# Sixty of a hundred indirect scatters, issued chunk by chunk in the stage before

## What was changed

A helper issues one scatter. GpSimd's loop over the chunks of the z stage is unrolled; behind each copy of scores it waits for that copy and issues three scatters. In chunk t these are the scatters of blocks 3t to 3t + 2, whose scores have then been copied. The look-up stage keeps the last 40.

```diff
+SOON = 3
...
+        def jump_scatter(pool, b):
+
+            pool.indirect_dma_start(jump, bass.IndirectOffsetOnAxis(ap=jump_at[:, b:b + 1], axis=0),
+                                    q_node[:, 1, b:b + 1], None).then_inc(jumps_set, 16)
...
                     pool.sem_inc(q_set, UNROLL)
-                    with pool.Fori(0, chunks // UNROLL) as i:
-                        for u in range(UNROLL):
-                            t = i * UNROLL + u
-
-                            pool.wait_ge(z_set, t + 3)
-                            alone(pool)
-                            pool.tensor_copy(q_node[:, :, bass.ds(t * CH, CH)],
-                                             z_out[:, u, :, D:Q].rearrange("p k q -> p q k")).then_inc(q_set, 1)
+                    for t in range(chunks):
+
+                        pool.wait_ge(z_set, t + 3)
+                        pool.tensor_copy(q_node[:, :, t * CH:(t + 1) * CH],
+                                         z_out[:, t % UNROLL, :, D:Q].rearrange("p k q -> p q k")).then_inc(q_set, 1)
+                        pool.wait_ge(q_set, t + (UNROLL + 1))
+                        for b in range(t * SOON, (t + 1) * SOON):
+                            jump_scatter(pool, b)
...
                     pool.iota(high_row[:, :], [[1, HI]], 0, 0, allow_small_or_imprecise_dtypes=True).then_inc(look_const, 1)
-                    for b in range(x_blocks):
-                        pool.indirect_dma_start(jump, bass.IndirectOffsetOnAxis(ap=jump_at[:, b:b + 1], axis=0),
-                                                q_node[:, 1, b:b + 1], None).then_inc(jumps_set, 16)
+                    for b in range(chunks * SOON, x_blocks):
+                        jump_scatter(pool, b)
```

## The computation

```python
h = relu(layernorm(x))
z_node = h @ Wn.T                       # 12500 x 128
a_src, a_dst, a_e = Wa[0, :d], Wa[0, d:2*d], Wa[0, 2*d:]
logits = z_node[src] @ a_src + z_node[dst] @ a_dst + z_edge @ a_e
e = leaky_relu(logits, 0.2)
alpha = softmax of e over the edges of one destination
out = x + segment_sum(alpha[:, None] * z_node[src], dst)
```

## Where the time went without the edit

| | us |
|---|---|
| median of 3 runs | 4894.37 |
| lowest, highest | 4890.46, 4896.33 |
| profiled execution, its own time | 4899.31 |
| its span in the trace | 4897.7 |
| TensorE busy | 3577.7 |
| VectorE busy | 3589.6 |
| ScalarE busy | 1103.7 |
| GpSimd busy | 3012.3 |

### Its profile

How to read it: one execution, slowest core, us unless ns; L and a number is a source line. 1 busy time by engine, 2 the same in 40 slices (tenths; PEclk the granted TensorE clock), 3 DMA queues, 4 the chain that set the end, 5 groups by cost and what they waited for, 6 DMA issues and landing times. The chain is left out here.

```text
span 4897.7 us, 134923 instructions
## 1 busy us (share of the span) xinstructions
PE 3577.7 (73%) x30741; PEld 3046.3 (62%) x30741; DVE 3589.6 (73%) x17012; ACT 1103.7 (23%) x3510; POOL 3012.3 (62%) x3121
## 2 busy tenths in 40 slices
PE   0077777777743777777761099999999996888887
PEld 0055555555543566666651089998988895766775
DVE  4466666566643999999988088888888885777776
ACT  0033333333332000000000022222222222333332
POOL 0065555555503777777778777777777777777210
PEclk9599999999957777766665578988898887999998
DMA  2244444444413477777771433333433335888767
GB/s 102 88 113 115 114 117 113 116 112 117 114 73 115 110 209 209 211 208 209 210 204 63 160 105 108 108 107 105 108 105 110 105 108 164 285 287 287 206 199 233
DMA packets 509945, 726.57 MB, mean 148 GB/s; under 512 B 100437, under 2 KB 362978, under 8 KB 508636
## 3 DMA queue, kind: packets, MB, share of 16 engines
q1 hardware_dynamic: 371292, 504.62, 32.8%
q0 software_dynamic: 79744, 161.60, 14.6%
q10 hardware_dynamic: 58774, 59.17, 3.5%
HBM read 553.76 MB, written 171.14 MB: 148 GB/s over the span
## 5 line engine op out<-in xcount | busy, mean ns | idle before, releaser
L954 POOL DMA_INDIRECT gath<-z_table,src_g x2125 | 2112.8, 994 | 659.2 <-issue 641.2
L1037 PE MATMUL ps_q<-q_part,low_hot 128*128 128x98 bf16 x9375 | 726.1, 249 | 287.5 <-DVE low_hot L1069 274.8
L1037 PEld LDWEIGHTS ps_q<-q_part,low_hot 128*128 128x128 bf16 x9375 | 610.9, 122 | 402.7 <-DVE low_hot L1069 402.7
L1448 PE MATMUL ps_a<-high_hot,low_hot 128*128 128x98 f32 x4608 | 817.9, 334 | 23.0 <-DVE high_hot L1491 7.4
L1077 DVE SCALAR_TENSOR_TENSOR picked<-high_row,high_e,ps_q 128x98 bf16<-128x98 f32 x3125 | 788.4, 312 | 24.9 <-PE ps_q L1037 1.8
L1448 PEld LDWEIGHTS ps_a<-high_hot,low_hot 128*128 128x128 f32 x4608 | 722.0, 230 | 118.5 <-issue 43.5
L577 POOL TENSOR_TENSOR product<-edge_f,v_edge 128x320 f32<-128x320 f32 x630 | 618.5, 1001 | 280.2 <-DVE r_e L690 270.4
L1491 DVE TENSOR_SCALAR high_hot<-count_row,digit_c,alpha_c 128x98 f32<-128x98 f32 x2304 | 785.0, 341 | 0.0
L1490 DVE TENSOR_SCALAR low_hot<-count_row,digit_c 128x128 f32<-128x128 f32 x2304 | 648.2, 281 | 130.8 <-PE ps_a L1448 64.4
L638 PEld LDWEIGHTS ps_s<-hot,hid 128*65 128x65 f32 x6300 | 474.5, 142 | 322.7 <-ACT hid L590 203.3
L1700 DVE TENSOR_SCALAR hot<-cols,offs,alpha_s 128x64 f32<-128x64 f32 x2145 | 523.3, 325 | 184.1 <-ACT alpha_s L1642 82.8
(11 more groups left out here) (304 smaller groups left out, 2660.6 us busy)
## 6 DMA issues: line engine op xcount, KB each, us to landing
rows<-stage SPq DMA_DIRECT2D x432, 320.0 KB
edge_f<-in_ea SPq DMA_DIRECT2D x636, 160.0 KB, 2.2
low_b<-lo_tab SPq DMA_DIRECT2D x625, 160.0 KB
stage<-gath SPq DMA_DIRECT2D x229, 320.0 KB
stage<-gath ACTq DMA_DIRECT2D x136, 320.0 KB
gath<-z_table,src_g POOLq DMA_INDIRECT x2125
ea<-in_ea SPq DMA_DIRECT2D x636, 40.0 KB, 1.8
stage<-gath POOLq DMA_DIRECT2D x60, 320.0 KB
```

The source lines that it names most:

```text
L954: pool.indirect_dma_start(rows[:, j, :], None, z_table, bass.IndirectOffsetOnAxis(ap=src_g[:, t:t + 1], axis=0)).then_inc(rows_in, 16)
L1037: ins = pe.matmul(ps_q[u][:, j * HI:(j + 1) * HI], low_hot[:, u, j * P:(j + 1) * P], q_part[:, k, :], start=(k == 0), stop=(k == 2))
L1448: pe.matmul(ps_a[k // QUAD % 4][:, at:at + HI], low_hot[:, k % HOTS, :], high_hot[:, k % HOTS, :], start=True, stop=True).then_inc(piece_d ...
```

## On the chip

Run time went up by 0.73%.

The kernel with the change takes 4931.01 us (median of 4 runs, 4927.95 to 4935.23); the kernel before, timed beside it, 4895.35 us. The ratio is 1.0073, with a 95% interval of 1.0056 to 1.0091: 35.7 us slower. The profiled execution took 4935.23 us (span 4933.6).

The account below looks back on a forecast made before the run. The prediction took GpSimd's pace to bound the z stage and saturated VectorE the look-up stage. A 37 us later look-up start less 11 us won back gave +26 us, so 4920 us, range 4906 to 4936.

Parts of the forecast that it names:

- The z stage falls to GpSimd's pace: z stage: copy, wait and three scatters take 5.2 us a chunk instead of 2.7, last copy moving from 1525.8 to about 1573.3.
- The look-up stage starts 37 us later: Start of the look-up stage: source-score store goes out at about 1574, so the stage begins some 37 us later than 1543.69.
- VectorE's look-ups carry the shift in full: Look-up stage: VectorE, saturated there at 97.48 us of 100, passes on the whole later start, +37 us.
- the rival on record: Look-up stage: VectorE's early 27.5 us one-hot wait shrinks, nearly eating the shift; about 4893 us; faster 0.05, same 0.05.
- The 11 us that it used to wait for GpSimd's chain are won back: End of the look-up stage: GpSimd's chain, about 95 us shorter, no longer keeps VectorE waiting; 37 - 11 = +26 us.
- All later stages just shift: Stages after the look-up stage: they only move later, with no further gain or loss, leaving +26 us.

## Review

### Why the prediction was right in direction and short in size

The main cause, as measured: three scatters per chunk give GpSimd 4.7 us of work in a stage whose chunks were 2.7 us apart. The chunks fell to 5.02 us, the look-up stage behind them started 36.7 us later (1580.4 instead of 1543.7), and the kernel took 4931.0 instead of 4895.4 us, a ratio of 1.0073 (1.0056 to 1.0091). With three memsets of 1.31 us in place of the three scatters, and no scatter in the z stage, a chunk took 4.17 us, and the look-up stage still started 19.2 us later than with nothing there. The change costs 38.2 us on the same scale. The other 19 us are, by the traces, GpSimd's longer chunks (10.1 us), one long gap (5.9) and a longer closing of the stage (2.9).

- **The z stage falls to GpSimd's pace.** The prediction had 5.2 us a chunk and the last copy at 1573; it was 5.02 us and 1568.3. The mechanism held: no copy but the first waited for VectorE. A chunk was 4.70 us almost throughout, so the estimate was half a microsecond too long; one gap of 6.2 us, which it did not have, brought the mean near it by luck. The gap goes with the count of scatters, as the last section shows; what makes it the runs don't show.
- **The look-up stage starts 37 us later.** It was 36.7, and that close match is luck: the last copy came 5 us earlier than forecast, but from the store of the source scores to the next stage took 11.8 us instead of 7.2. In that stretch GpSimd still had the last chunk's three scatters to issue, until 4.4 us after the store, which the forecast left out.
- **VectorE's look-ups carry the shift in full.** They did: the last pick moved by 37.4 us, and its early wait for one-hot input stayed (27.5 us before, 27.4 after), so the rival on record, that this wait shrinks and eats the shift, did not come.
- **The step that failed: "The 11 us that it used to wait for GpSimd's chain are won back".** Only 4.8 us were: the look-up stage took 1029.8 us before and 1024.9 us after. The forecast saw VectorE and GpSimd at the end of the stage and left out SyncE, which reads the scattered scores back only after its last load of one-hot input. In the kernel before, that read was issued 22.1 us before the softmax stage and ended only about 1 us ahead of the stores of GpSimd's chain, which hid it. With that chain shorter it is the last to end: the softmax stage starts 16.7 us after its issue, and VectorE idles 7.2 us. It took some 15.5 us, with little left to run beside it, instead of 18.8, and most of the 4.8 us are that difference. With the sixty scatters left out entirely the figures are 16.5 and 7.2 us, and the kernel took 4891.5 us, a few microseconds under the one before. With the change and the read-back moved to ScalarE's queue, VectorE idled only 0.7 us there, so the 7.2 us are the read-back's; but three waits for one-hot input, 7.5 us in all, came up beside it, and the kernel took 4928.2 us.
- **All later stages just shift.** The softmax stage started 31.9 us later; the profiled executions differ by 35.9 us, the medians by 35.7. The last 4 us lie in the last edge stage, where the kernels are the same: from its first to its last matmul it took 728.0 us before and 732.4 after, and 724.9 to 736.6 in the profiles of the experiments. I take them as that stage's spread, which is argued and not shown.

The estimate of 37 us lost at the start of the look-up stage and 11 us won back at its end, 26 us in all, became 36.7 - 4.8 = 31.9 at the softmax stage, and 35.7 in the medians.

One cost was missed altogether, though the change hides it: the scatters' traffic beside the z stores. With one scatter per chunk GpSimd had time to spare, and yet the look-up stage started 12 us later (81.2 instead of 69.2 us after GpSimd's first copy of scores), and the kernel took 4900 to 4905 us, where the kernel before took 4896 to 4897 beside it. With as many 4-byte values as the sixty scatters write, sent from ScalarE's queue, it started 15.3 us later than with none. So neither one scatter per chunk nor such writes from that queue made this place free.

The Trainium skill, page "Perfetto Trace Analysis", section "DMA Instruction — SWDGE (GPSIMD)", says that the profiled end of such a DMA is the end of descriptor generation, not of the movement of data. The trace agrees: a scatter occupies GpSimd for 1.19 us, and lands 4.4 us after issue (median; 2.5 us at the least). GpSimd's next copy starts as the third scatter's 1.18 us end, at 1534.24, so it is this time, and not the landing, that holds up the copies.

### What to carry to other kernels

Work put beside a stage needs slack in each iteration, on the engine that issues it and on the DMA engines that the stage's stores use. Here 4.7 us on GpSimd in a step of 2.7 us cost more than was saved later, and one scatter a step, which GpSimd had time for, still cost 12 us through the stores. Before counting a saving at the end of a stage, list every queue that must finish there, the transfers of SyncE too, with issue time and duration; the second to last sets what can be won, here a read-back only about 1 us ahead of the last. Moving the transfer that ends last can bring up other waits, here 7.5 us for the loads it then ran beside.

### What the hardware showed that I had not expected

- Tiny scattered writes were dear beside a large store. In 40 us of the z stage with one scatter per chunk, 13 scatters moved 0.02 MB and took 7.1% of the DMA engines' time, and the z stores beside them moved 3.51 MB, against 4.29 MB in the kernel before.
- The long gap between two scatters stands at a fixed count. In every trace of this case, wherever a stage has so many scatters, GpSimd idles behind the 39th, and again behind the 78th. In the kernel before these two gaps are 3.56 and 3.88 us, as the lines below show (idle in brackets), and its mean spacing of 1.59 us holds them both. In the look-up stage it lies between 3.2 and 4.1 us in all traces; in the z stage it was 6.17 us with the change, and 6.80 with the read-back moved besides. What makes it was not tried.

```profile
1608.65 1.20 POOL L1010 DMA_INDIRECT jump<-q_node,jump_at  x1 [3.56 <-issue]
...
1670.58 1.20 POOL L1010 DMA_INDIRECT jump<-q_node,jump_at  x1 [3.88 <-issue]
```

- The z stores, on 125 partitions, ran at a flat 109 GB/s and about a third of the DMA engines' time, and the read-back to 125 partitions, 1562.5 KB, took some 15 us at a similar share, while the look-up stage moved 210 GB/s. The Trainium skill, page "DMA: Bandwidth & Descriptors", section "Why a DMA increments its semaphore by 16 and not by 1", says that such a DMA is spread over the largest number of engines, up to 16, that divides the slowest dimension of both its sides. By that rule it would be 5 for 125 partitions, an estimate. A share of 5/16 = 0.31 fits the busy tenths of 3; no run here changed the partition count.
- From the store of the source scores to the next stage took 7.2 us where GpSimd was idle, 8.9 us behind memsets and 11.8 us behind scatters. Behind scatters, GpSimd's last one ended at 1573.0, 4.4 us after that store and 7.4 us before the next stage; the last memset ended 5.2 us before it. Why it is 2.2 us more behind scatters was not tried.
